# A Flamingo block on one core: Wo and W split into fp16 parts, Wo turned by wide DMA transposes, V as three fp16 products

## The edit

Wo and W are each scaled by a power of two from their own largest value and split into a high and a low fp16 part. ScalarE and VectorE write the high parts of Wo between the evictions of G; the low parts are written by VectorE (three of eight pieces) and GpSimd (five of eight, a multiply and then a subtraction, 1024 columns each). Sixteen DMA transposes of 128 x 1024 fp16 turn the parts of Wo; they write over Wo's fp32 memory, so those of the first half wait for the low parts of the first two, then four pieces, and those of the second half for seven and then eight. V is three fp16 products in place of each fp32 one, and the groups rotate over three pairs of banks in place of two. The second eviction pair of V waits for all sixteen transposes, as it writes where their source lies. The loads of x wait for half or all of V, and the second half of x goes behind two tiles' loads of FFN weights.

```diff
-BS = (2.0 ** 15 / (2 * KH), 2.0 ** 15 / 2)
+BS = 2.0 ** 15 / (2 * KH)
+FS = 2.0 ** 14
+VS = 2.0 ** -15
 MAXIMA = 2 * NJ + 4
+DVE_HIGH, ACT_HIGH = (0, 2, 4, 5), (1, 3, 6, 7)
+DVE_LOW = (2, 6, 7)
+POOL_LOW = (0, 1, 3, 4, 5)
+ORDER = ((0, 0), (0, 1), (1, 0), (1, 1), (2, 0), (3, 0), (2, 1), (3, 1))
...
-        woT = [raf[:, i:i + 512] for i in 2 * (8192, 8704, 0, 512, 1024, 1536) + (0, 512, 8192, 8704)]
+        wo16 = vaf[:, 8192:16384].bitcast(F16).rearrange("p (k m n) -> p k m n", k=2, m=DM)
+        woT16 = XA[:, :, :].rearrange("p t n -> p (t n)").bitcast(F16).rearrange("p (f k h n) -> p f k h n", f=2, k=2, h=NJ)
+        w_high = [raf[:, 512 * c:512 * c + 512].bitcast(F16) for c in range(4)]
+        w_low = [raf[:, i:i + 512].bitcast(F16) for i in (8192, 8704, 2048, 2560)]
...
         def v_bank(j, f):
 
-            return (B4B5 if j >= NJ - 2 else B01, B23)[f]
+            if j >= NJ - 2:
+                return (B4B5, B23)[f]
+            return (B4B5, B01, B23)[(2 * j + f) % 3]
...
-            sp.wait_ge(woT_done, H)
-            sp.wait_ge(s_wo, H // 2)
-            for b in range(B):
+            sp.wait_ge(cq_done, 2 * NJ)
+            sp.wait_ge(kr_done, NJ)
+
+            def turn_wo(m, f, k):
+
+                sp.dma_start_transpose(out=woT16[:, f, k, :, m * P:(m + 1) * P],
+                                       in_=wo16[:, k, m, 1024 * f:1024 * f + 1024]).then_inc(l_oT[f], 16)
+
+            def turn_split(n, k):
+
+                (wait_high, wait_low)[k](sp, n)
+                turn_wo(ORDER[n][0], ORDER[n][1], k)
+
+            for k, free in ((0, 2), (1, 4)):
+                for n in range(free):
+                    wait_low(sp, n)
+                for n in (0, 2):
+                    turn_split(n, k)
+            for n in (4, 5):
+                for k in range(2):
+                    turn_split(n, k)
+            for k, free in ((0, 7), (1, 8)):
+                for n in range(free):
+                    wait_low(sp, n)
+                for n in (1, 3, 6, 7):
+                    turn_split(n, k)
+            sp.wait_ge(v_done, NJ)
+            for b in range(2):
                 sp.dma_start(XA[:, TB * b:TB * (b + 1), :], x_t[b]).then_inc(l_x[b], 16)
-            sp.wait_ge(v_done, NJ)
+            for c in range(2):
+                wait_w_low(sp, c)
...
+                if t == 2:
+                    sp.wait_ge(v_done, 2 * NJ)
+                    for b in range(2, B):
+                        sp.dma_start(XA[:, TB * b:TB * (b + 1), :], x_t[b]).then_inc(l_x[b], 16)
...
-            for i in range(2):
-                pool.wait_ge(s_mx, 2 * i + 2)
-                pool.partition_all_reduce(mxa[:, 2 * i:2 * i + 2], mx[:, 2 * i:2 * i + 2], P, RMAX).then_inc(s_mxa, 1)
+            for i, cols in enumerate((slice(0, 3), slice(3, 4))):
+                pool.wait_ge(s_mx, cols.stop)
+                pool.partition_all_reduce(mxa[:, cols], mx[:, cols], P, RMAX).then_inc(s_mxa, 1)
+
+            def scaled_low(n, high, part, scale, out, done):
+
+                pool.tensor_scalar(part, part, scale, None, ALU.mult).then_inc(s_up, 1)
+                pool.wait_ge(s_up, n + 1)
+                pool.tensor_tensor(out, part, high, ALU.subtract).then_inc(done, 1)
+
+            for n, k in enumerate(POOL_LOW):
+                m, f = ORDER[k]
+                cols = slice(1024 * f, 1024 * f + 1024)
+                pool.wait_ge(s_scl, 5)
+                wait_high(pool, k)
+                scaled_low(n, wo16[:, 0, m, cols], wo_sb[:, m, cols], scl[:, 6:7], wo16[:, 1, m, cols], wo_low_pool)
+            for c in range(2, 4):
+                pool.wait_ge(s_wh, c + 1)
+                pool.wait_ge(g_done, 2 * H)
+                scaled_low(len(POOL_LOW) + c - 2, w_high[c], raf[:, 4096 + 1024 * c:5120 + 1024 * c], scl[:, 1:2], w_low[c], w_low_pool)
...
+            def wo_sum(k):
+
+                if k % 2 == 0:
+                    act.wait_ge(l_wo[k // 2], 16)
+                if k:
+                    act.wait_ge(s_wo, k)
+                act.activation(absolute, wo_sb[:, k // 2, 1024 * (k % 2):1024 * (k % 2) + 1024], ACT.Abs,
+                               accum_out=mx_wo[:, k:k + 1]).then_inc(s_wo, 1)
+
+            def w_high_part(c):
+
+                act.wait_ge(s_scl, 3)
+                act.wait_ge(g_done, H)
+                act.activation(w_high[c], raf[:, 4096 + 1024 * c:5120 + 1024 * c], ACT.Copy, scale=scl[:, 1:2]).then_inc(s_wh, 1)
+
+            def wo_high(n):
+
+                m, f = ORDER[n]
+                act.wait_ge(s_scl, 5)
+                cols = slice(1024 * f, 1024 * f + 1024)
+                act.activation(wo16[:, 0, m, cols], wo_sb[:, m, cols], ACT.Copy, scale=scl[:, 6:7]).then_inc(wo_high_act, 1)
+
+            for k in range(3):
+                wo_sum(k)
             act.wait_ge(s_scl, 2)
             act.wait_ge(t_done, H)
             for n in range(2 * H):
                 src = (B01, B23)[h % 2][:, q, :]
                 act.activation(GA[:, 0, 2 * q:2 * q + 2, :, h * L:h * L + L].rearrange("p m b l -> p (m b) l"),
                                src.rearrange("p (k l) -> p k l", l=L), ACT.Copy, scale=scl[:, 0:1]).then_inc(g_high, 1)
-                if n % 3 == 2 and n < 26:
-                    k = n // 3
-                    if k % 2 == 0:
-                        act.wait_ge(l_wo[k // 2], 16)
-                    if k:
-                        act.wait_ge(s_wo, k)
-                    act.activation(absolute, wo_sb[:, k // 2, 1024 * (k % 2):1024 * (k % 2) + 1024], ACT.Abs,
-                                   accum_out=mx_wo[:, k:k + 1]).then_inc(s_wo, 1)
-                if n == 3:
-                    wo_copy(0)
-                    wo_copy(1)
+                if 1 <= n < 6:
+                    wo_sum(n + 2)
+                if n in (9, 11, 13, 15):
+                    wo_high(ACT_HIGH[(n - 9) // 2])
+                if n in (18, 20, 22, 24):
+                    w_high_part((n - 18) // 2)
...
-            wo_copy(2)
-            wo_copy(3)
+                if j == 0 and f:
+                    for half in range(2):
+                        act.wait_ge(l_oT[half], 16 * NJ)
+                act.activation(VA[:, 2 * f:2 * f + 2, 0, j, :], v_bank(j, f)[:, :, :], ACT.Copy, scale=VS).then_inc(v_high, 1)
...
-            def turn_wo(h):
-
-                if h == 0:
-                    for m in range(DM):
-                        pe.wait_ge(l_wo[m], 16)
-                if h >= 2:
-                    pe.wait_ge(woT_copied, h - 1)
-                for m in range(DM):
-                    mm = pe.transpose(B45[h % 2][:, m * P:(m + 1) * P], wo_sb[:, m, h * P:(h + 1) * P], ident[:, :])
-                mm.then_inc(woT_done, 1)
-
 
             pe.wait_ge(t_copied, H)
             pe.wait_ge(at_copied, NJ)
                         mm = pe.matmul((B01, B23)[h % 2][:, mm_, m * BL:(m + 1) * BL], wq_sb[:, h, d0:d0 + P],
                                        T_sb[:, h, :], start=True, stop=True)
                     mm.then_inc(g_done, 1)
-                if h == 1:
-                    turn_wo(0)
-                    turn_wo(1)
-
-            turn_wo(2)
-            turn_wo(3)
 
             def turn_x(t):
 
 
             def values(j, f):
 
-                if j == 0:
-                    pe.wait_ge(g_low, 2 * (H - 1 + f))
-                elif j != NJ - 2 or f:
-                    pe.wait_ge(v_low, 2 * (j - 1) + f + 1)
-                else:
-                    pe.wait_ge(woT_copied, H)
+                n = 2 * j + f
+                if n in (1, 2):
+                    pe.wait_ge(g_low, 2 * (H - 2 + n))
+                elif n:
+                    pe.wait_ge(v_low, n - 2 if n <= 2 * (NJ - 2) else n - 1)
+                if f == 0 and j % (NJ // 2) == 0:
+                    pe.wait_ge(l_oT[2 * j // NJ], 16 * NJ)
+                if f == 0 and j % 2 == 0:
+                    pe.wait_ge(s_wh, j // 2 + 1)
+                    wait_w_low(pe, j // 2)
                 for b in range(2 * f, 2 * f + 2):
-                    for e in range(2):
-                        if b == 0:
-                            pe.wait_ge(woT_copied, 2 * j + e + 1)
-                        mm = pe.matmul(v_bank(j, f)[64 * e:64 * e + 64, b % 2, :],
-                                       W_sb[:, 2 * j + e, b * L:(b + 1) * L], woT[2 * j + e], start=True, stop=True)
+                    for k, (wp, op) in enumerate(((0, 0), (0, 1), (1, 0))):
+                        for e in range(2):
+                            h = 2 * j + e
+                            col = h % 4 * BL + b * L
+                            mm = pe.matmul(v_bank(j, f)[64 * e:64 * e + 64, b % 2, :], (w_high, w_low)[wp][h // 4][:, col:col + L],
+                                           woT16[:, h // NJ, op, h % NJ, :], start=(k == 0), stop=(k == 2))
                 mm.then_inc(v_done, 1)
...
+            def value_scale():
+
+                _, r = power(1, mxa[:, 2:3])
```

(139 more changed lines are left out.)

## The computation

```python
def xattn(hidden_q, kv_c, Wq, w_kc_q, w_kc_kv, W_qr, W_kr, Wo):   # B=4, S=512, D=512, L=64, H=16, K=D_C=128
    q_hk = (hidden_q @ Wq.T).reshape(b, s, H, K)
    q_big = einsum('bshk,hkq->bshq', q_hk, w_kc_q)
    kv_rope = kv_c * cos + rotate_half(kv_c) * sin
    q_r = einsum('bshq,hqr->bhsr', q_big, W_qr)
    k_r = einsum('bld,hdr->bhlr', kv_rope, W_kr)
    attn = softmax(einsum('bhsr,bhlr->bhsl', q_r, k_r))
    ctx_c = einsum('bhsl,bld->bhsd', attn, kv_rope)
    ctx_lat = einsum('bhsd,hkd->bshk', ctx_c, w_kc_kv)
    return ctx_lat.reshape(b, s, H * K) @ Wo.T

x = x + tanh(g_xattn) * xattn(layernorm(x), ctx, ...)
x = x + tanh(g_ffn) * bit_ffn(layernorm(x), ...)      # quantised gate, value and output products, HID=2048
```

## Where the time went without the edit

| | |
|---|---|
| median of 3 runs | 483.12 us (483.02 to 483.29) |
| profiled execution, own time | 483.14 us |
| its span in the trace | 481.4 us |
| granted clock of TensorE | 1.0 throughout |
| TensorE busy | 463.8 us (96%) |
| VectorE / ScalarE / GpSimd busy | 394.8 / 299.5 / 123.4 us |
| G products, L835 | 29.4 us, first at 40.7, last until 72.6 us |
| Wo's transposes on TensorE, L820, x64 | 8.7 us busy, from 45.8 to 100.6 us |
| V products, L866, x128 | 30.1 us busy |
| TensorE busy from 56 to 98 us | 42.0 of 42 us |
| TensorE busy from 98 to 132 us | 30.9 of 34 us |
| GpSimd busy from 40 to 105 us | 1.9 us |

### Profiler output for the unedited kernel

One profiled execution on the slowest core, in us unless ns is written; L12 is line 12 of the kernel. 1 busy time (PEld: TensorE's weight loads), 2 busy tenths in 40 slices (PEclk: granted clock), 3 DMA queues, 4 the chain that ended last, 5 costly groups with the idle time before them and its releaser, 6 DMA issues.

```text
span 481.4 us, 7129 instructions
## 1 busy us (share of the span) xinstructions
PE 463.8 (96%) x2358; PEld 229.3 (48%) x2358; DVE 394.8 (82%) x730; ACT 299.5 (62%) x429; POOL 123.4 (26%) x183
## 2 busy tenths in 40 slices
PE   7997999999899999999999997999999999999996
PEld 6776784433444444544544443444444444444442
DVE  2388687656968999999999997999998989888783
ACT  3665997655755888888867863544555544555440
POOL 0000000002322222233332231234544444443510
PEclk9999999999999999999999999999999999999999
DMA  8997000057657999999979952142443344433424
GB/s 258 336 391 304 1 0 1 0 177 273 187 195 188 245 261 236 296 233 241 226 161 216 213 117 63 36 81 57 94 102 79 80 94 91 93 82 80 101 67 109
DMA packets 120381, 73.00 MB, mean 152 GB/s; under 512 B 96160, under 2 KB 102816, under 8 KB 119840
## 3 DMA queue, kind: packets, MB, share of 16 engines
q1 hardware_dynamic: 119520, 72.31, 59.0%
q10 hardware_dynamic: 832, 0.33, 0.3%
HBM read 45.61 MB, written 4.19 MB: 103 GB/s over the span
## 4 chain that ended last, share of the span: by engine, by line
PE 59%; DVE 23%; ACT 11%; issue 4%; DMA 2%; POOL 1%; ACTq 0%; DVEq 0%; POOLq 0%
PE B L982 23%; PE B L1004 10%; DVE RA L1171 7%; PE B L866 5%; PE B L835 4%; ACT RA L603 4%; PE B L893 3%; PE B L921 3%; DVE ssum L1256 3%; DVE RA L1163 3%; ACT RA L610 2%; PE B L974 2%; PE B L777 1%; PE B L758 1%; PE B L820 1%
## 5 line engine op out<-in xcount | busy, mean ns | idle before, releaser
L982 PE MATMUL B<-GA,RA 128*128 128x512 bf16 x512 | 116.2, 380 | 0.0
L893 PE MATMUL B<-GA,RA 128*128 128x512 f16 x384 | 86.2, 379 | 1.1 <-DVE RA L1246 1.1
L921 PE MATMUL B<-VA,RA 128*128 128x512 f16 x384 | 85.3, 379 | 1.6 <-DVE RA L1163 1.6
L982 PEld LDWEIGHTS B<-GA,RA 128*128 128x128 bf16 x512 | 47.5, 98 | 59.9 <-issue 7.3
L707 ACT ACTIVATE GA<-B,unscale 128x512 f32<-128x512 f32 x64 | 43.2, 686 | 35.9 <-PE B L982 31.1
L1004 PE MATMUL B<-VA 128*128 128x512 bf16 x256 | 59.8, 379 | 1.1 <-DMA VA<-VA 1.1
L893 PEld LDWEIGHTS B<-GA,RA 128*128 128x128 f16 x384 | 37.1, 98 | 48.2 <-issue 5.0
L921 PEld LDWEIGHTS B<-VA,RA 128*128 128x128 f16 x384 | 37.5, 98 | 45.0 <-issue 2.1
L1316 DVE SCALAR_TENSOR_TENSOR VA<-B,unscale,GA 128x512 f32<-128x512 f32 x64 | 47.0, 746 | 13.3 <-PE B L982 10.8
L435 POOL TENSOR_TENSOR RA<-RA,rsum 128x1024 f32<-128x1024 f32 x16 | 36.2, 2262 | 78.6 <-DVE rsum L1260 78.6
L1004 PEld LDWEIGHTS B<-VA 128*128 128x128 bf16 x256 | 25.0, 98 | 31.6 <-DVE XA L1364 1.6
(11 more groups left out here) (138 smaller groups left out, 689.9 us busy)
## 6 DMA issues: line engine op xcount, KB each, us to landing
RA<-L_ffn_gate_w SPq DMA_DIRECT2D x16, 512.0 KB, 4.5
RA<-L_ffn_out_w SPq DMA_DIRECT2D x16, 512.0 KB, 5.2
RA<-L_ffn_val_w SPq DMA_DIRECT2D x16, 512.0 KB, 5.6
VA<-L_xattn_Wq SPq DMA_DIRECT2D x4, 1024.0 KB, 12.6
XA<-L_xattn_Wo SPq DMA_DIRECT2D x4, 1024.0 KB, 13.7
XA<-x SPq DMA_DIRECT2D x4, 1024.0 KB, 10.1
out<-XA SPq DMA_DIRECT2D x16, 256.0 KB, 2.2
VA<-L_xattn_w_kc_q SPq DMA_DIRECT2D x4, 384.0 KB, 5.2
```

Of the source, the lines that this page charges most:

```text
L893: mm = pe.matmul(B01[:, half, :], xnT[:, s, xp, m, :], GA[:, gp, m, b, 512 * half:512 * half + 512], start=(n == 0), stop=(n == 3 * DM - 1))
L921: mm = pe.matmul(B45[s][:, :], probT[:, s, pp, j, :], VA[:, b, vp, j, :], start=(j == 0 and n == 0), stop=(j == NJ - 1 and n == 2))
L982: mm = pe.matmul(bank, xqT[:, s, m, :], w[:, c // 2, 2 * (c % 2):2 * (c % 2) + 2, :, m, :], start=(first and m == 0), stop=(not first and ...
```

## Timing with the edit

New time over old: 1.0398, so slower.

The changed kernel takes 502.46 us (median of 4 runs, 501.95 to 502.61) against 483.18 us for the kernel before on the same chip: a ratio of 1.0398, with a 95% interval of 1.0385 to 1.0410. The forecast was 481.0 us, in a range of 473.5 to 487.5 us.

The account below looks back on a forecast made before the run. TensorE was taken to bound the kernel before the first scores, with V's shorter products eaten by the wait for the transposes. The sum was +0.7 - 1.6 - 1.1 = -2 us: 481.0 us, range 473.5 to 487.5 us.

Parts of the forecast that it names:

- That V's evictions would wait for all sixteen transposes, and that these would hang on GpSimd: Ahead of the first scores: V's second eviction waits for every transpose of Wo, the last landing at 89.4 us.
- The start of GpSimd's work: After the first evictions of G: Wo's scale is ready at 56 us and GpSimd then makes five low parts.
- GpSimd's piece: Each low part of Wo on GpSimd: subtraction 2.2 us plus multiply estimated at 1.5 us; five take 18.5 us, until 74.5.
- The transposes, 1.3 us each and 3.2 us to the landing: Behind GpSimd's last piece: one transpose of the first half and eight of the second, from 74.5 to 89.4 us.
- From the last landing to the first scores: From 89.4 to about 106 us: an eviction pair (2.4 us), nine low parts at 1.35 us, some 2 us for x.
- That G's later end would be hidden: Ahead of V: G ends later, near 79 us, as ScalarE and VectorE carry the splitting, but at no cost in time.
- The 2.7 us to be gained behind the first scores: Among the first tiles: three shorter groups save 1.6 us, and FFN weights behind only half of x save 1.1 us.
- the wait for the FFN weights: Behind the first scores: the weights landed only at 122.22 us behind all of x; moving half gives back perhaps 1 us.
- the way to the other side: GpSimd needs 5 us a piece, or transposes follow more slowly: scores at 113 us, time 488 us; chance of slower 0.33.

## Review

### Why the prediction was wrong

The main cause of the 19.3 us: the low part of Wo, five of whose eight pieces GpSimd makes, is ready only at 90.8 us, and V can't pass its second eviction until the transposes behind it have landed, at 105.3 us. V's first product, at 93.95 us, waited for the same piece and its transpose. With GpSimd's multiply left out of the five pieces the kernel took 489.2 us, and with all eight pieces on VectorE 490.9 us, against 502.5 us as changed and 483.2 to 483.9 us before. No run kept GpSimd's timing and let V's second eviction pass before the last landing, so what that wait alone costs is not shown.

- **That V's evictions would wait for all sixteen transposes, and that these would hang on GpSimd: right.** It was the chain of the forecast's sum, and the trace shows it: V's evictions idle for 7.6 us until 105.36 us, behind a last transpose issued at 102.1 us.
- **The start of GpSimd's work, forecast at 56 us: wrong by 6.9 us.** The scale was ready at 56.7 us and the first high part at 57.5 us, but the first piece started at 62.89 us. GpSimd had just run a reduction over partitions, at 55.4 us, and its next ordinary instruction started 7.1 us behind the end of that. With the second reduction left out and a one-column multiply behind the first one, the multiply took this gap (7.2 us), the first piece started at 57.87 us, and the kernel was at 15.3 us over the kernel before in place of 19.3. The Trainium skill, GPSIMD Engine Reference, section 2.1 Instruction dispatch, puts about 6 us on the first call to a freshly loaded kernel of GpSimd, measured from a MODIFY_POOL_CONFIG instruction to the call. This trace is near it: two such instructions of 85 ns each stand at 55.7 and 55.8 us, and the first piece starts 7.0 us behind the second; that a load fills this time is not shown.
- **GpSimd's piece, forecast at 3.7 us: the term that was mis-sized most, by 9.4 us over five pieces.** The subtraction's 2.2 us came from a row of this kernel and held. The multiply's 1.5 us was an estimate without a row; it measured 2.84 us with VectorE idle and 3.1 to 3.9 us beside it. Five pieces took 27.9 us where 18.5 were forecast. Leaving the multiply out gave back 13.9 us of the time.
- **The transposes, 1.3 us each and 3.2 us to the landing: right.** Nine issues and a landing took 14.4 us, where 14.9 were forecast. With the eight transposes of the low parts left out, the time fell by 6.8 us, as only those behind GpSimd's last piece count.
- **From the last landing to the first scores, forecast at 16.6 us: 18.9 us.** x's first tile was normalised only behind the low part of V that waited for the landing (TensorE idle for 5.9 us), and then four groups ran at the lower clock, 1.9 us each. Keeping TensorE busy ahead of V and of x's first transpose held the clock at 2.4 GHz through the gap, though not through the wait for x's first tile, and brought 1.0 us of these 2.3, none of which reached the end.
- **That G's later end would be hidden: right for the changed kernel, wrong with GpSimd's pieces as early as forecast.** G's last products ended at 81.5 us, with 79 forecast, and V's first product waited until 93.95 us anyway. But with both the second reduction and the multiply of the five pieces left out, the pieces were ready at 71.2 us (74.5 forecast), the last landing came at 88.0 us (89.4 forecast), G ended at 84.5 us and GpSimd's low parts of W behind it set the first scores, at 110.8 us, 4.8 us later than the sum had it, and the kernel was still 5.9 us over the kernel before. The sum has no term for these two pieces.
- **The 2.7 us to be gained behind the first scores: none came.** From the first scores to the end both kernels need 376.1 us. V's last groups are shorter, 1.49 us in place of 1.94, but the chain of the first tiles runs through the softmax and the FFN weights and not through TensorE. The forecast took the wait for the FFN weights for queueing behind x, and 122.22 us for their landing. That row of the kernel before is the third sum over these weights; the first ran at 117.38 us without a wait for a transfer. The wait that its chain shows is the landing of one load whose buffer has just been freed: 4.19 us in the chain of the kernel before, 4.33 us in that of the kernel after, with half of x's loads moved away. The first sum and the wait in the kernel before:

```profile
117.38 1.04 ACT L603 ACTIVATE RA<-RA 128x1024 f32<-128x1024 f32 x1
...
119.58 4.19 DMA RA<-L_ffn_gate_w
```

The chain of waits of the kernel after shows it behind the sums that free the buffer:

```profile
135.81 2.09 ACT RA L689 x4
137.91 4.33 DMA RA<-L_ffn_gate_w
```

The two mis-sized terms of GpSimd (6.9 + 9.4 us), the 2.3 us behind the landing, less 0.5 us for the transposes, move the first scores from the 106 us of the forecast to 124.1 us; the trace has 124.15. These 18.1 us and the 2.7 us that did not come behind the scores make up nearly all of the 21.5 us by which the forecast missed. The forecast did name a slower GpSimd as the way to the other side, but at 5 us a piece (5.6 measured) and 488 us: it stretched one term and left the start out.

### What to carry to other kernels

Work that moves to GpSimd needs a duration from a row for every instruction in it, and an estimate for one of them should be as long as its slowest neighbour, not shorter: here the one-input multiply took longer than the two-input subtraction. When transposes leave TensorE for the transfer queue, ask first when their last source is ready, since one wait for all of them makes the slowest engine of the splitting the clock of the whole stage. A stage's idle helper may also be the one that serves the next stage: the two pieces of W on GpSimd stood ahead of the small instruction that the first tile of x needed.

### What the runs showed of the hardware

- A reduction over partitions on GpSimd is short in its own row (0.37 us), but the next ordinary instruction started 7.1 us behind it, 7.2 us where it was a one-column multiply, and 6.9 us where it was the subtraction. The trace of the changed kernel shows this as idle time with no engine named. Ahead of it stand two short instructions of GpSimd's queue:

```profile
L483 POOLq MODIFY_POOL_CONFIG  x2: 85/85/85, 55.7 to 55.8; - x2
```

- GpSimd's and VectorE's instructions on SBUF stretched each other. GpSimd's multiply took 2.84 us alone and up to 3.90 us beside VectorE; a low part of VectorE that started at 66.34 us, 0.26 us into a subtraction of GpSimd, took 2.95 us in place of 1.28. The Trainium skill, SBUF — State Buffer, section "SBUF: two separate sides", has a VectorE instruction with two SBUF inputs and a GpSimd instruction that reads SBUF share a pair of ports, which the one that starts first holds for its whole instruction. The trace agrees within 0.3 us: the subtraction had 1.9 us to go, and waiting for its end and then running would take 3.2 us. A multiply of GpSimd that started at 74.44 us, behind a low part of VectorE that still had 1.2 us to go, took 3.90 us where this would give 4.0.

```profile
66.34 2.95 DVE L1198 SCALAR_TENSOR_TENSOR VA<-XA,scl,VA 128x1024 f16<-128x1024 f32 x1
```

- The multiply of 1024 fp32 columns in place on GpSimd (2.84 us alone) is slower than the subtraction of two inputs into fp16 (2.12 us alone).
- A DMA transpose issued behind 2 MB of plain loads of the same queue landed after 7.4 us in the changed kernel and 9.8 us in the run that kept TensorE busy, against a median of 3.1 us. In the latter it held up the scores and took back the 1.0 us that the clock had brought.
